# One unrolled program for eight batches, heads in pairs with fp32 scores, reciprocals spread through DRAM

### What is the reference?

```python
x = x + attn(_layernorm(x), qkv_w, qkv_b, out_w, out_b)      # 8 x 512 x 128, 16 heads of 64
x = x + ffn(_layernorm(x), W, b, lora_down, lora_up, down_aux, up_aux)
x = x + mamba2_and_mlp(_layernorm(x), ...)                   # state 128, inner 256, 4 heads
x = x + ffn(_layernorm(x), ...)

def attn(x, qkv_w, qkv_b, out_w, out_b):
    q, k, v = jnp.split(jnp.einsum('bse,ehd->bshd', x, qkv_w) + qkv_b, 3, axis=-1)
    logits = jnp.einsum('bqhd,bkhd->bhqk', q, k) / 8.0
    logits = jnp.where(tril, logits, large_negative)
    probs = jax.nn.softmax(logits, axis=-1)
    return jnp.einsum('bqhd,hde->bqe', jnp.einsum('bhqk,bkhd->bqhd', probs, v), out_w) + out_b
```

### What was edited?

- The loop, its blocks and its barriers go. All batches are one block; slots run on from -96 to 96 x 8 + 130, 12 to a pair of heads, and each step of pair g (or batch b) stands at a fixed slot counted from the pair's (the batch's) own. Semaphores count through the whole program. The tail of a batch starts behind its attention, beside that of the next batch.
- Q and K are projected apart for a pair (three fp32r passes each, 128 x 512). The scores are plain fp32 products of Q and K with a 64-deep contraction, the two heads in the upper and the lower rows of the array, into one bank for each head.
- Masked scores go straight to Pr and are exponentiated in place. The transposes of a pair go to one double bank and are copied out for both heads at once. G, its splits and Sm are gone.
- The reciprocals go by DMA to DRAM and back, broadcast over 64 partitions, in place of GpSimd, TensorE and ScalarE.
- The product of attention goes to its own tile O instead of over V. Some tail steps move: u to GpSimd, the four heads' M to tiles of their own, and the order of the convolutions.

```diff
+PERIOD = 12
+BATCH_SLOTS = PERIOD * PAIRS
+TAIL_SLOTS = 130
+UNITS = ((0, 1), (2,), (3,))
+ORDER = tuple((t, hh) for t in range(NT) for hh in range(2))
+S_AT = (0, 4, 8)
+MASK_AT = (1, 1, 2, 2, 5, 5, 9, 9)
+EXP_AT = (2, 2, 3, 3, 6, 6, 10, 11)
+TURN_AT = (6, 10, 14)
+COPY_AT = (7, 7, 11)
+COPY3_AT = 15
+ATTEND_AT = (17, 17, 18, 19)
+INVERT_AT = 12
+R_AT = 13
+NORMALISE_AT = 21
+Q_AT, K_AT = -11, -7
+QE_AT, KE_AT = -10, -6
...
-        psT = [bank("psT0"), bank("psT1")]
+        psT = bank("psT", 2)
...
+        SLOTS = range(-BATCH_SLOTS, BATCH_SLOTS * batch + TAIL_SLOTS)
...
+            def spread(g):
+                p = g % PAIRS
+                sp.wait_ge(s["rden_ready"], g + 1)
+                for hh in range(2):
+                    sp.dma_start(r_rows[g % 4, hh].rearrange("(t q) -> q t", q=P),
+                                 rden[:, 2 * p + hh, :], allow_slow_non_contiguous=True).then_inc(s["r_written"], 16)
+                sp.wait_ge(s["r_written"], 32 * (g + 1))
+                if g >= 2:
+                    sp.wait_ge(s["o_ready"], g - 1)
+                for hh in range(2):
+                    sp.dma_start(R[g % 2][HD * hh:HD * hh + HD, :],
+                                 r_rows[g % 4, hh:hh + 1].to_broadcast([HD, TOK])).then_inc(s["r_loaded"], 16)
...
-                def project_g(h):
...
-                    three_passes(psG[:], (mh[:, h, :], ml[:, h, :]), (hTh[:], hTl[:])).then_inc(s["g_full"], 1)
...
+                    wh, wl = (wqh, wql) if kind == "q" else (wkh, wkl)
+                    cols = slice(P * (i % PAIRS), P * (i % PAIRS) + P)
+                    last = three_passes(psG[:], (wh[:, cols], wl[:, cols]), (hTh[:], hTl[:]))
...
-                def scores(u):
...
-                        last = three_passes(psS[u % 2][:, bank_at(t):bank_at(t) + w], (Gh[h % 2][:, q], Gl[h % 2][:, q]),
-                                            (hTh[:, 0:w], hTl[:, 0:w]))
-                    last.then_inc(s["s_full"], 1)
...
+            def scores(g, unit):
+                if unit == 0:
+                    pe.wait_ge(s["q_ready"], g + 1)
+                    pe.wait_ge(s["k_ready"], g + 1)
+                if g or unit:
+                    pe.wait_ge(s["sm_ready"], 8 * g + 2 * UNITS[unit][0])
+                for t in UNITS[unit]:
+                    w = tile_cols(t)
+                    for hh in range(2):
+                        half = slice(HD * hh, HD * hh + HD)
+                        last = nc.tensor.matmul(psS[hh][:, bank_at(t):bank_at(t) + w], Q[g % 2][half, P * t:P * t + P],
+                                                K[g % 2][half, 0:w], start=True, stop=True)
+                last.then_inc(s["s_full"], 1)
+
+            def turn(g, unit):
+                pe.wait_ge(s["p_ready"], 8 * g + 2 * UNITS[unit][-1] + 2)
+                if unit == 0 and g >= 1:
+                    pe.wait_ge(s["pt_dve"], g)
+                elif unit:
+                    pe.wait_ge(s["pt_act"], 3 * g + unit + 1)
+                for hh in range(2):
+                    for t in UNITS[unit]:
+                        for j in range(t + 1):
+                            at = TOK * hh + bank_at(t) + P * j
+                            last = nc.tensor.transpose(psT[:, at:at + P],
+                                                       Pr[hh][:, TRI_AT[t] + P * j:TRI_AT[t] + P * j + P], ident)
+                last.then_inc(s["t_full"], 1)
...
-                def turn_r(p):
...
-                        last = nc.tensor.transpose(ps[:, P * t:P * t + P], R[:, P * t:P * t + P], ident)
...
-                def copy_r(p):
...
-                def split_g(h):
...
+            def mask_and_max(g, n):
+                t, hh = ORDER[n]
+                m = 8 * g + n
...
+                dve.wait_ge(s["s_full"], 3 * g + unit_of(t) + 1)
+                if g >= 1:
+                    dve.wait_ge(s["t_full"], 3 * (g - 1) + unit_of(t) + 1)
...
+            def normalise_o(g):
+                b, p = divmod(g, PAIRS)
+                dve.wait_ge(s["pv_done"], g + 1)
+                dve.wait_ge(s["r_loaded"], 32 * (g + 1))
...
+                nc.vector.tensor_tensor(O[:, p, :], psO[:], R[g % 2][:], ALU.mult).then_inc(s["o_ready"], 1)
...
-        with nc.Fori(1, batch) as i:
-            with nc.Block() as block:
-
-                iteration(i, i - 1, (i + 1) % batch, block)
-            nc.all_engine_barrier(sems_to_clear=loop_sems)
```

More of the change, by code:

```diff
@@ L52 @@
 a_mv a_rstd n1_ready x1b_ready
-b_mv b_r12 n_ready
+b_mv b_r12 u_ready n_ready
 dt_abs dt_exp dt_ready dta_ready da_ready
@@ L58, with unit_of @@
 out_dma
+qk_loaded eye_loaded v_loaded loaded tail_loaded su_dve su_act su_pool
 """.split()
+def unit_of(t):
+    return max(t - 1, 0)
 def tile_cols(t):
     return P * (t + 1)
[L68 to L78, removed]
 def bank_at(t):
     return P if t == 1 else 0
+S_AT = (0, 4, 8)
[10 more added lines that the diff above has]
+QE_AT, KE_AT = -10, -6
+V_AT = (3, 7, 9, 11, 21, 33, 45, 57)
+VE_AT = (4, 8, 10, 12, 22, 34, 46, 58)
+OUT_AT = (97, 99, 101, 103, 106)
+PE_TAIL = {
[5 rows of a table added]
+AT = dict(
+    x1=107, rstd1=108, x1b=109, norm1=110, n1T=112, x2=115, r12=116, n=120, u=121, nT=123, dtx=126,
+    softplus=126, dt_exp=128, softplus_end=129, pads=(130, 132, 127, 129), conv=(131, 133, 128, 130),
+    tanh=(137, 139, 132, 134), silu=(138, 140, 133, 135), ztanh=(133, 137), zsilu=(134, 138), decay=143,
+    bc=(144, 145, 146), xdt=(148, 150), scan=(151, 152, 154, 155, 158, 159, 162, 163),
+    mul=(152, 153, 155, 156, 159, 160, 163, 164), y=(165, 175), ysq=(166, 176), ss=180, rs=181, u2=182, ssum=183,
+    r3=184, h3=185, x2b=186, h3T=187, gelu=(190, 192), x3=196, rstd4=197, x3b=199, norm4=199, n4T=203, x4=205)
+CONV_ORDER = (2, 3, 0, 1)
+FRONT = dict(load=26, stats=40, rstd=41, norm=48, nxT=60, h=62, split=79, xb=110)
+LOW_AT, WV_AT = -40, -9
+FOLD_AT = {4: ["out_b"], 6: ["lora1"], 8: ["lora2"], 10: ["lora3"]}
 def layer(nc, a, out):
+    batch = a["x"].shape[0]
+    pairs = PAIRS * batch
     with ExitStack() as ctx:
@@ L107, in layer @@
         neg_one = sb("neg_one", [P, NT * MHEADS])
[L108 to L112, removed]
+        PT = [sb(f"PT{i}", [P, 2, 4 * NT - 3, P]) for i in range(2)]
+        raw = PT[0][:].rearrange("p h j q -> p (h j q)")
+        wq, wk, wv = (raw[:, i * HEADS * HD:(i + 1) * HEADS * HD] for i in range(3))
         wo = sb("wo", [P, PAIRS, P])
-        bq = sb("bq", [P, PAIRS, 2])
+        bq = sb("bq", [P, PAIRS])
+        bk = sb("bk", [P, PAIRS])
         bv = sb("bv", [P, PAIRS])
@@ L158, in layer @@
         V = sb("V", [P, NT, HEADS * HD])
[L159 to L163, removed]
+        O = sb("O", [P, PAIRS, TOK])
+        Q = [sb(f"Q{i}", [P, TOK]) for i in range(2)]
+        K = [sb(f"K{i}", [P, TOK]) for i in range(2)]
+        nb = sb("nb", [P, PAIRS * 2 * NT])
         den = sb("den", [P, HEADS, NT])
@@ L166, in layer @@
         Pr = [sb(f"Pr{i}", [P, TRI]) for i in range(2)]
-        R = sb("R", [P, TOK])
+        R = [sb(f"R{i}", [P, TOK]) for i in range(2)]
         x1 = sb("x1", [P, NT, P])
+        r_rows = nc.dram_tensor("r_rows", [4, 2, TOK], F32).ap()
         st = sb("st", [P, NT, 6])
@@ L202, in layer @@
         bc = sb("bc", [P, TRI])
-        Lall = sb("Lall", [P, 2 * TRI])
-        L = [Lall[:, i * TRI:(i + 1) * TRI] for i in range(2)]
+        Lall = sb("Lall", [P, MHEADS * TRI])
+        M = [Lall[:, h * TRI:(h + 1) * TRI] for h in range(MHEADS)]
+        acc = [Lall[:, c * TOK:(c + 1) * TOK] for c in range(4)]
+        gl = Lall[:, 5 * TOK:9 * TOK].rearrange("p (f n) -> p f n", f=4)
         def in_l(i):
             return Lall[:, i * TOK:(i + 1) * TOK].rearrange("p (t e) -> p t e", e=P)
[L210 to L214, removed]
         yd = sb("yd", [P, 2, TOK])
-        yz = sb("yz", [P, 2, TOK])
+        yz = zs
         y2 = yd
@@ L263, in layer @@
                       (dt_bias, "dt_bias"), (a_log, "a_log"), (d_col, "d_col"), (mnorm, "mnorm"), (b1, "b1"), (b2, "b2")]
-        QK_LOADED = 3 * 16
+        QK_LOADED = 4 * 16
         ATTENTION_LOADED = 16 * len(attention_loads)
         TAIL_LOADED = 16 * len(tail_loads)
[L267 to L282, removed]
@@ L305, in layer @@
[L305 to L316, removed]
@@ new lines, in layer, with pair_steps, pair_at, batch_steps @@
+        SLOTS = range(-BATCH_SLOTS, BATCH_SLOTS * batch + TAIL_SLOTS)
+        def pair_steps(k, table):
+            return [(g, n) for n, at in enumerate(table) for g in [(k - at) // PERIOD]
+                    if (k - at) % PERIOD == 0 and 0 <= g < pairs]
+        def pair_at(k, at):
+            return [g for g, _ in pair_steps(k, (at,))]
+        def batch_steps(k, table):
+            return [(b, n) for n, at in enumerate(table) for b in [(k - at) // BATCH_SLOTS]
+                    if (k - at) % BATCH_SLOTS == 0 and 0 <= b < batch]
@@ new lines, in batch_at, with front_at, g_uses, x_uses @@
+        def batch_at(k, at):
+            return [b for b, _ in batch_steps(k, (at,))]
```

(241 more changed lines are left out.)

1403 lines of the change are left out of this document (553 added, 850 removed), and 10 rows, old and new, of tables (PE_AT, PE_TAIL).

### What does the profiler show before the change?

How to read it: one execution, slowest core, us unless ns; L and a number is a source line. 1 busy time by engine, 2 the same in 40 slices (tenths; PEclk the granted TensorE clock), 3 DMA queues, 4 the chain that set the end, 5 groups by cost and what they waited for, 6 DMA issues and landing times. The chain is left out here.

```text
span 1365.5 us, 22247 instructions
## 1 busy us (share of the span) xinstructions
PE 1165.6 (85%) x6797; PEld 830.6 (61%) x6797; DVE 825.0 (60%) x2332; ACT 711.8 (52%) x1972; POOL 563.5 (41%) x932
## 2 busy tenths in 40 slices
PE   7999898978989789988999799897899979997545
PEld 6666665666656656666566666566666756665223
DVE  3554679437783577645886277844777458753542
ACT  3665575626655376445756266463665447552301
POOL 2232545426252354334553263523634345533432
PEclk9999999999999999999999999999999999999566
DMA  4000000000000000000000000000000000000000
GB/s 135 1 2 1 8 1 1 1 17 1 0 1 1 18 1 1 0 9 10 1 1 1 17 1 1 1 1 17 1 0 1 1 17 1 1 0 9 0 1 8
DMA packets 12978, 10.01 MB, mean 7 GB/s; under 512 B 2218, under 2 KB 11712, under 8 KB 12864
## 3 DMA queue, kind: packets, MB, share of 16 engines
q1 hardware_dynamic: 12048, 7.47, 1.8%
q10 hardware_dynamic: 816, 1.05, 0.2%
HBM read 6.42 MB, written 2.10 MB: 6 GB/s over the span
## 5 line engine op out<-in xcount | busy, mean ns | idle before, releaser
L755 ACT ACTIVATE Pr<-Sm,nb 128x128 f32<-128x128 f32 (+3 forms) x512 | 286.6, 560 | 312.8 <-DVE nb L932 312.5
L932 DVE CUSTOM_DVE_ANT_0 Sm<-psS,mask 128x128 f32<-128x128 f32 (+3 forms) x512 | 242.0, 483 | 243.6 <-PE psS L401 241.3
L1177 POOL TENSOR_TENSOR Gl<-G,Gh 128x512 fp32r<-128x512 f32 x120 | 158.9, 1324 | 404.0 <-DVE Gh L923 265.4
L399 PE MATMUL psS<-hTh,Gh 128*128 128x128 f32 (+3 forms) x512 | 211.5, 413 | 84.2 <-issue 43.1
L475 PE MATMUL psT<-eye_row,Pr 128*128 128x128 f32 x1280 | 207.4, 277 | 10.6 <-ACT PT L764 10.6
L399 PEld LDWEIGHTS psS<-hTh,Gh 128*128 128x128 f32 x512 | 100.3, 196 | 169.5 <-issue 117.0
L505 PE MATMUL psO<-PT,V 128*64 128x512 f32 (+3 forms) x1024 | 185.6, 464 | 0.8 <-issue 0.8
L475 PEld LDWEIGHTS psT<-eye_row,Pr 128*128 128x128 f32 x1280 | 159.8, 143 | 42.0 <-ACT PT L764 17.5
L401 PE MATMUL psS<-hTh,Gl 128*128 128x128 f32 (+3 forms) x512 | 169.0, 330 | 0.0
L400 PE MATMUL psS<-hTl,Gh 128*128 128x128 f32 (+3 forms) x512 | 168.5, 329 | 0.0
L764 ACT COPY PT<-psT 128x128 f32<-128x128 f32 (+2 forms) x384 | 135.9, 358 | 0.9 <-PE psT L475 0.7
(11 more groups left out here) (184 smaller groups left out, 1954.5 us busy)
## 6 DMA issues: line engine op xcount, KB each, us to landing
xin<-in_x SPq DMA_DIRECT2D x8, 256.0 KB, 3.0
out<-x SPq DMA_DIRECT2D x8, 256.0 KB, 2.2
PT<-in_wq_t SPq DMA_DIRECT2D x1, 512.0 KB, 3.7
PT<-in_wk_t ACTq DMA_DIRECT2D x1, 512.0 KB, 5.4
PT<-in_wv SPq DMA_DIRECT2D x1, 512.0 KB, 6.7
wo<-in_wo SPq DMA_DIRECT2D x1, 512.0 KB, 7.4
w<-in_w SPq DMA_DIRECT2D x2, 256.0 KB
win_t<-in_win_t SPq DMA_DIRECT2D x1, 386.0 KB
```

What stands on the lines that cost most here:

```text
L399: nc.tensor.matmul(ps, lh, rh, start=True, stop=False)
L755: nc.scalar.activation(Pr[h % 2][:, TRI_AT[t]:TRI_AT[t] + w], Sm[n % 3][:, 0:w], ACT.Exp, bias=nb[:, n:n + 1], scale=-1.0, accum_out=den[: ...
L932: nc.vector.tensor_tensor_reduce(out=Sm[n % 3][:, 0:w], in0=psS[use_of(h, t) % 2][:, bank_at(t):bank_at(t) + w], in1=mask[:, TOK - w:TOK], ...
L1177: nc.gpsimd.tensor_tensor(Gl[h % 2][:], G[:], Gh[h % 2][:].bitcast(F32), ALU.subtract).then_inc(s["gl_ready"], 1)
```

### How fast was the old version?

| what | value |
|---|---|
| median time of 3 runs | 1367.27 us (1366.84 to 1367.96) |
| span of the profiled execution | 1365.5 us |
| TensorE matmul busy | 1165.6 us (85%) |
| TensorE weight load busy (overlaps) | 830.6 us (61%) |
| VectorE busy | 825.0 us (60%) |
| ScalarE busy | 711.8 us (52%) |
| GpSimd busy | 563.5 us (41%) |
| DMA | 10.01 MB, mean 7 GB/s |

### What did the forecast say?

The prediction took TensorE to bound the kernel while attention runs. It summed 60 us of start, 936 of TensorE's busy time, 95 of its idle time and 110 of tail to about 1200 us, and predicted 1195 us, range 1110 to 1290.

### What happened to the run time?

The kernel now needs 1.0% less time.

The changed kernel takes 1353.73 us (median of 3 runs, 1351.35 to 1357.51) against 1367.27 us: ratio 0.9897, 95% interval 0.987 to 0.9924. The forecast was 1195 us, 1110 to 1290: a gain of 1% came where 12.6% was forecast.

What follows compares the result with a forecast made beforehand.

Steps and rivals of the forecast that it cites:

- TensorE bounds the attention stretch, so what leaves TensorE leaves the time: Between 60 and 1250 us TensorE, busy 1059.6 of 1190 us, sets the time; work removed from its order shortens the kernel.
- Row-split fp32 scores of two heads share the array and give 1.4 us a pair, 91 us: Score products in attention: a pair's four tiles cost 2.5 us in place of 3.9, saving 91 us over 64 pairs.
- Idle time of 90 to 100 us: TensorE's idle time in the attention stretch, 130 us before: fewer drains and no G split cut it; alternating banks limit that.
- Busy time of 936 us at the clock of before: TensorE's work left in the attention stretch, about 936 us, after savings of 91 us on scores and 32 us on transposes.
- The last batch's tail stays near 110 us: After attention: the last batch's tail, a latency chain with TensorE busy only 57 of 115 us, stays at 110 us.
- The strongest way to end slower: Attention: row-split products run serially, 4 to 5 us a pair, and late reciprocals stall VectorE: near 1400 us; slower, chance 0.06.

### Why was the prediction wrong?

The main cause of the measured outcome: the change moves the spread of the softmax reciprocals into a trip through DRAM, and its write, 1024 packets of 4 bytes a pair, is waited for 9.8 us once it is issued. The copy back into R, the tile by which VectorE scales the pair's output, so lands some 14 us after VectorE made the reciprocals. In 37 of the 64 pairs VectorE stood still for it (15.8 us from reciprocal to multiplication in the pair looked at), and as the next pair's reciprocal comes behind that in VectorE's order, the delay is not caught up. With the trip left out the kernel took 1250.06 us, with the same bytes written in runs of 16 it took 1258.27 us, against 1353.73 us. So the rest of the change is worth about 110 us (8%), and the write's layout took 95 of them back. Up to 32 of the 95 came by way of the output's store, which stands behind the write in SyncE's queue: moved to ScalarE's queue alone it gave 1321.99 us, and on top of the 16-byte runs nothing (1260.19 us).

The forecast added up 60 us of start, 936 of TensorE's busy time, 95 of its idle time and 110 of tail, 1201 us. The changed kernel's terms are 60 + 996 + 194 + 105 = 1355; without the trip they are 60 + 955 + 135 + 99 = 1249.

- *TensorE bounds the attention stretch, so what leaves TensorE leaves the time.* This step failed. It held for the kernel before (1060 of 1190 us busy). In the changed kernel another bound took over in many pairs, a loop from VectorE through SyncE's queue back to VectorE, to which the sum gave no term, and TensorE's idle time rose from 130 to 194 us.
- *Row-split fp32 scores of two heads share the array and give 1.4 us a pair, 91 us.* Right in mechanism: two heads' 512 columns took 1.06 us, forecast 1.01. The Trainium skill, "TensorE: Matmul & The Clock Gate", Part 3, says that products in distinct row groups of the array run concurrently; the trace agrees, for one full-height fp32 product of 512 columns has the same duration, 1.13 us, as the two of both heads. With the trip left out TensorE was busy 955 us in the attention stretch, forecast 936.
- *Idle time of 90 to 100 us.* This is the term that was mis-sized: 194 us as measured, of which the trip made 59; with it left out 135 us were idle, 40 more than forecast. What that kernel still shows is alternation on single score banks (58 us of waiting for the masking) and waits in the tail's own chain (the longest 20.8 us in all, for VectorE's layer norm).
- *Busy time of 936 us at the clock of before.* It came to 996 us. In the pair shown the granted clock fell to half in an idle stretch of 5.19 us and was back at full only about 4 us after work had begun again. The attention stretch had a mean clock of 0.91, without the trip 0.96, at which the same products took 955 us. About 40 us (996 less 955) of the 104 that the trip costs are thus slower products and about 60 us (194 less 135) idle time; 19 us of the 60 by which the busy time was missed have nothing to do with the trip.
- *The last batch's tail stays near 110 us.* Right: 105 us here and 99 us without the trip.
- *The strongest way to end slower: the reciprocals' DMA arrives late and VectorE stalls for each pair, near 1400 us.* The late DMA half of it is what happened; the other half, products that run one after the other, did not. The late DMA was named and not priced. No row of before had a store of 4-byte pieces (the output landed in 2.2 us, in pieces of 512 bytes). What the schedule hides could have been worked out: issue at slot 13, use at slot 21, 12 slots to a pair, so 8/12 of the forecast pair of 1031 / 64 = 16.1 us, 10.7 us, against the 14.2 us that the trip took to land. (In the kernel with 16-byte runs, where VectorE never waits for the copy, it comes to the multiplication 14.3 us after the reciprocals in the mean, but 9.2 us after them at the earliest.)

Two beliefs of the study fell too. That undoing the spread would bring the gain back: put back on GpSimd, TensorE and ScalarE it gave only 20 us (1334.05 us), for TensorE then waited 73 us for GpSimd, whose copy stood behind a chain of the tail. That the wait goes with the number of packets: half of them were still waited for 8.1 us.

What stays open is why the write is so slow to complete. Its packets end within about 2 us of the issue, and nothing else runs on the queue until the completion. The number alone isn't the reason: from 1024 to 512 packets the wait fell by 1.7 us, and at that slope the 256 of the 16-byte layout would still be waited for some 7 us (an estimate), not 1.6. The two layouts also differ in the size of a piece and in where the pieces fall in DRAM, and no run here separates these. The Trainium skill, "DMA: Bandwidth & Descriptors", Specifications, says that transfers under 512 bytes are done as read-modify-write; both layouts are under it, one was waited for 9.8 us and the other 1.6, so that line doesn't tell them apart. The Trainium skill, "DMA: Bandwidth & Descriptors", "Latency and other measured facts", puts the fixed cost of a DMA near 2 us; the 16-byte layout agrees (2.5 us from issuing the write to issuing the copy back, in the mean), the 4-byte one does not (10.9 us).

### What carries over to other kernels?

Before moving a small step from an engine to DMA, price its whole trip from the instruction that makes the data to the one that uses it, completion of the write included, and compare it with the time that the schedule leaves; then look whether the user and the next maker stand in one engine's order, since then the trip can't overlap with itself, and whatever it takes beyond what the schedule hides is paid in each round. Below that little is paid (8 us are left between 16-byte runs and no trip at all), so the first microseconds cut off are worth most: here 1.7 us less of waiting a pair brought 51 us, the next 6.5 us 45. Choose the layout of a scattered store so that each partition writes one run, and let the reader take the stride: here that was worth 95 of 1354 us for 0.4 us more of VectorE a pair. A queue with a long wait in it delays all that stands behind it, here the output's store, which cost 32 us by starting late. The same holds for an engine's order: before a step goes to an engine, look for the longest chain that may stand ahead of it there (13.7 us on GpSimd here).

### What did the runs show of the hardware?

- A DRAM write of 512 or 1024 pieces of 4 bytes at a stride of 512 bytes on the memory side was waited for 8.1 and 9.8 us once issued, though in the larger one its packets end within 2 us of the issue; the 1024 values in runs of 16 bytes were waited for 1.6 us. These lines are the DMA activity from 716 to 719 us in the changed kernel, 40 slices of 75 ns (the write was issued at 715.89, and the copy back at 728.03):

```profile
DMA  0000000000287760007878200000000000000000
q1 hardware_dynamic: 1056, 0.00, 16.8%
```

- Two fp32 products with a 64-deep contraction in the upper and lower rows of the array, writing to two banks, take 1.06 us for 512 columns each, at full clock; a single one with a 128-deep contraction lasts 1.13 us, as the two together.
- In an idle stretch of TensorE of 5.19 us (to 735.71) the granted clock fell to the 1.2 GHz level, which the rows show from 733 to 740 us (0.57, 0.50, 0.50, 0.73 in steps of 2 us), though TensorE was busy from 735.7 on.
